# A tile's two row sends issued one behind the other, each pair behind the landing of the last

**Trace summary.** How to read it: one execution, slowest core, us unless ns; L and a number is a source line. 1 busy time by engine, 2 the same in 40 slices (tenths; PEclk the granted TensorE clock), 3 DMA queues, 4 the chain that set the end, 5 groups by cost and what they waited for, 6 DMA issues and landing times.

```text
span 416.9 us, 9170 instructions
## 1 busy us (share of the span) xinstructions
PE 336.5 (81%) x2646; PEld 275.1 (66%) x2646; DVE 258.2 (62%) x836; ACT 208.9 (50%) x480; POOL 204.4 (49%) x156
## 2 busy tenths in 40 slices
PE   1789999879739758338539998999999999999980
PEld 1667757666527446216317876888888888888870
DVE  5953656688736856439406675776666766666750
ACT  1554984867645555235105544555555555555540
POOL 5023810003755645715775554456655556655662
PEclk9999986998885965759757999999999999999995
DMA  7999398962731425533457998668776887674442
GB/s 144 307 337 377 124 406 337 383 222 72 260 131 54 145 100 133 190 68 100 138 106 94 150 149 115 89 98 117 102 106 93 114 103 101 97 90 50 55 49 30
DMA packets 82224, 61.86 MB, mean 148 GB/s; under 512 B 55799, under 2 KB 75800, under 8 KB 80736
## 3 DMA queue, kind: packets, MB, share of 16 engines
q1 hardware_dynamic: 68418, 42.65, 38.7%
q0 software_dynamic: 13760, 18.63, 26.4%
HBM read 15.76 MB, written 35.27 MB: 122 GB/s over the span
## 4 chain that ended last, share of the span: by engine, by line
PE 64%; DVE 10%; issue 9%; ACT 6%; another core or an unknown queue 5%; DMA 1%; POOL 1%; ACTq 0%; SPq 0%; DVEq 0%; POOLq 0%
PE bank L1679 22%; PE bank L1666 20%; PE bank L1560 3%; PE bank L1562 3%; PE bank L1546 2%; PE bank L1513 2%; PE bank L1420 2%; PE bank L1381 2%; PE bank L1411 2%; ACT reg_p L693 1%; DVE reg_h L1316 1%; POOL out L590 1%; PE bank L1500 1%; DVE reg_a L844 1%
## 5 line engine op out<-in xcount | busy, mean ns | idle before, releaser
L590 POOL DMA_INDIRECT out<-reg_h,meta x74 | 116.5, 1575 | 80.1 <-DVE reg_h L1322 36.4
L1666 PE MATMUL bank<-reg_z,w1s 128*128 128x256 f16 (+1 forms) x936 | 114.6, 273 | 15.0 <-ACT reg_a L784 9.2
L1679 PE MATMUL bank<-w2s,reg_h 128*128 x888 | 113.1, 278 | 10.4 <-issue 6.3
L569 POOL DMA_INDIRECT slot_rows<-reg_z,slots x64 | 65.2, 1019 | 93.5 <-DVE slots L1136 61.3
L1666 PEld LDWEIGHTS bank<-reg_z,w1s 128*128 x936 | 89.2, 99 | 29.1 <-issue 17.2
L1679 PEld LDWEIGHTS bank<-w2s,reg_h 128*128 128x128 f16 x888 | 87.6, 99 | 24.5 <-issue 13.1
L784 ACT ACTIVATE reg_a<-bank,b1s 128x256 f32<-128x256 f32 (+1 forms) x156 | 70.5, 462 | 51.2 <-PE bank L1666 21.5
L796 ACT ACTIVATE reg_h<-bank,meta 128x256 f32<-128x256 f32 x74 | 35.0, 473 | 76.6 <-PE bank L1679 59.0
L1322 DVE SCALAR_TENSOR_TENSOR reg_h<-reg_w,meta,reg_h 128x256 f32<-128x256 f32 x74 | 35.9, 485 | 57.8 <-ACT reg_h L796 47.3
L1316 DVE SCALAR_TENSOR_TENSOR reg_h<-reg_a,reg_h 128x256 f16<-128x256 f32 (+1 forms) x156 | 64.6, 414 | 5.4
L1314 DVE TENSOR_SCALAR reg_h<-reg_a 128x256 f16<-128x256 f32 (+1 forms) x156 | 46.0, 295 | 23.0 <-ACT reg_a L784 12.0
(11 more groups left out here) (228 smaller groups left out, 367.5 us busy)
## 6 DMA issues: line engine op xcount, KB each, us to landing
slot_rows<-reg_z SPq DMA_DIRECT2D x8, 1360.0 KB, 9.8
reg_h<-w SPq DMA_DIRECT2D x12, 512.0 KB, 9.3
out<-reg_p SPq DMA_DIRECT2D x8, 512.0 KB
reg_w<-w SPq DMA_DIRECT2D x4, 512.0 KB, 10.8
out<-reg_z SPq DMA_DIRECT2D x1, 1280.0 KB, 15.0
out<-reg_h,meta POOLq DMA_INDIRECT x74
reg_a<-inv_rows SPq DMA_DIRECT2D x6, 193.5 KB
reg_a<-masks SPq DMA_DIRECT2D x1, 1056.0 KB, 11.2
```

Of the source, the lines that this page charges most:

```text
L569: nc.gpsimd.indirect_dma_start(out=slot_rows, out_offset=bass.IndirectOffsetOnAxis(ap=slots[:, side, n:n + 1], axis=0), in_=x2w[:, n % RIN ...
L590: nc.gpsimd.indirect_dma_start(out=out.rearrange("t p c -> (t p) c"), out_offset=bass.IndirectOffsetOnAxis(ap=meta[:, p, s, 0:1], axis=0), ...
L1666: last = mm(bank[(0, 2, 3)[n % 3]][:, 0:rows_of(p)], w1s[:, wp, bass.ds(expert[p], 1), kt, j * P:(j + 1) * P].rearrange("p e c -> p (e c)" ...
L1679: last = mm(bank[4 + n % 4][:, 0:H], hT[:, p % 2, hp, f, s * P:(s + 1) * P], w2s[:, wp, bass.ds(expert[p], 1), f, :].rearrange("p e c -> p ...
```

**Starting point.**

- time, median of 3 runs: 417.58 us
- profiled execution: own time: 418.69 us
- profiled execution: span: 416.9 us
- mean granted TensorE clock: 0.887
- PE busy: 336.5 us (81%)
- DVE busy: 258.2 us (62%)
- ACT busy: 208.9 us (50%)
- POOL (GpSimd) busy: 204.4 us (49%)
- 64 sends, L569, on POOL: 65.2 us, 1019 ns each
- 74 adds, L590, on POOL: 116.5 us, 1575 ns each
- software DMA queue: 13,760 packets, 18.63 MB, 26.4% of 16 engines

**Task.**

```python
    # h = embedding + spectral features; h = h + local attention(layernorm(h))
    T = b * s                                   # 4096 tokens
    A = T * K                                   # K = 2 experts for each token
    cap = max(1, int(math.ceil(CF * A / E)))    # 1280 rows for each of E = 8 experts
    logits = xf @ router_w + router_b
    probs = jax.nn.softmax(logits, axis=-1)
    topk_p, topk_i = jax.lax.top_k(probs, K)
    topk_p = topk_p / jnp.clip(topk_p.sum(-1, keepdims=True), 1e-09)
    ...
    rank = jnp.arange(A) - starts[se]
    keep = rank < cap
    slot = jnp.where(keep, se * cap + rank, E * cap)
    buf = jnp.zeros((E * cap + 1, d), x.dtype).at[slot].set(xf[st])
    buf = buf[:-1].reshape(E, cap, d)
    h = jax.nn.gelu(jnp.einsum('ecd,edf->ecf', buf, w1) + b1[:, None, :], approximate=False)
    eo = jnp.einsum('ecf,efd->ecd', h, w2) + b2[:, None, :]
    ...
    out = jnp.zeros_like(xf).at[st].add(eo_flat[slot] * w)
```

**Patch.**

`send_rows` now takes both sides of a tile together. Before the pair of tile k of a chunk it waits until the k pairs ahead of it in this chunk have landed, on both semaphores. The number of sends, their data and their destinations stay as they were. No wait is put between the last pair of one chunk and the first of the next.

```diff
-            def send_rows(c, side):
+            def send_rows(c):
 
                 pool.wait_ge(slots_ready, c + 1)
-                for n in chunk_tiles(c):
+                for k, n in enumerate(chunk_tiles(c)):
                     pool.wait_ge(x_lo, n + 1)
-                    nc.gpsimd.indirect_dma_start(
-                        out=slot_rows,
-                        out_offset=bass.IndirectOffsetOnAxis(ap=slots[:, side, n:n + 1], axis=0),
-                        in_=x2w[:, n % RING, :], in_offset=None).then_inc((sent_low, sent_high)[side][c], 16)
+                    wait(pool, sent_low[c], 16 * k)
+                    wait(pool, sent_high[c], 16 * k)
+                    for side in range(2):
+                        sent = (sent_low, sent_high)[side][c]
+                        nc.gpsimd.indirect_dma_start(
+                            out=slot_rows,
+                            out_offset=bass.IndirectOffsetOnAxis(ap=slots[:, side, n:n + 1], axis=0),
+                            in_=x2w[:, n % RING, :], in_offset=None).then_inc(sent, 16)
 
             for c in range(len(CHUNKS)):
-                send_rows(c, 0)
-                send_rows(c, 1)
+                send_rows(c)
```

**Outcome.** New time over old: 1.0566, so slower.

The kernel after the change took 441.94 us (median of 10 runs, 439.74 to 447.2), the kernel before in the same runs 418.67 us (10 runs, 414.94 to 423.12). The ratio is 1.0566 with a 95% interval of 1.0513 to 1.062: slower, by about 23 us.

A forecast was written before the change was run, and what follows sets the result against it. The prediction took TensorE and the router's chain to set the pace before the change; slower sends would then delay unit 7 by 28 us. Added to 417.6 us, this gave 445 us, within 424 to 463 us.

The forecast's parts named there:

- The price of a pair: GpSimd's row sends: issue and landing wait make a pair of sends take 5.0 us instead of 2.5.
- the number of pairs that pay it: GpSimd's row sends: 32 pairs at 5.0 us take 160 us from 99.67 us, ending near 259 us instead of about 213.
- Unit 0 late, and hidden behind unit 7: Start of expert work: unit 0's matmuls come about 20 us later, a delay contained in unit 7's, not added to it.
- Unit 7: 28 us forecast: Unit 7's first matmul: load at 260 us plus 8 us gives 268 us against 239.56 us, so 28 us.
- TensorE runs at its old pace to the end: Units from unit 7 on: TensorE keeps its old pace, so the kernel's end moves from 417.6 to 445 us.
- the backlog of adds behind the sends: GpSimd after the sends: adds start near 260 us with a backlog that may hold the results' ring for some us.

**Why the prediction was right in direction and size, and where its steps missed.**

The change lets GpSimd issue the next tile's pair of row sends only when the last pair has landed. It was predicted at 445 us (424 to 463), slower; it took 441.94 us against 418.67 us. The 32 tiles are sent in 4 chunks of 8. The expert work is cut into units: unit 0 needs the sends of the first two chunks, unit 7 those of all four.

**Main cause: the latency of a landing, waited for 28 times, in a chain that ends in the load of unit 7.** GpSimd waited 70.7 us for landings of its own sends, the last send went out 38 us later, and unit 7 started 18.6 us later. With the waits taken out and the order kept, the kernel took 421.3 us, so the waits carry about 19 to 21 of the 23 us. With one more pair allowed under way it took 408.35 us: the same transfers, the same bytes, and most of the landing is covered by the next pair's issue; waits for landings fell to 13.2 us. What costs is that nothing is issued while a landing is waited for, not how much is moved.

**The price of a pair was right on average; the number of pairs that pay it was wrong.** The prediction took 2.77 us from the end of a send's issue to the next one, from an add late in the kernel, got 5.0 us for a pair, and charged it to all 32 pairs: 160 us, an end near 259 us. But a chunk's last pair is followed by no wait, so only 28 pairs pay it. At the prediction's own prices the sends take 28 x 5.0 + 4 x 2.5 = 150 us, which ends near 250 us. The trace of the change has the last issue ending at 250.57 us and the last landing at about 252 us. Its 28 pairs with a wait took 5.05 us each on average, and the 4 without one 2.2 to 2.9 us. The average hides a spread: where nothing else is busy GpSimd idles 2.26 us for a landing and a pair takes 4.5 us, but the first wait took 6.54 us, beside a load of 1,024 KB, and some later ones 3.4 to 4.5 us. That the price fell on the average of these was luck, since it was read from an add.

From issue to landing a send took 2.4 us at the median. The Trainium skill, DMA: Bandwidth & Descriptors, Anatomy of one DMA — SWDGE (gpsimd) path, gives a fixed cost of about 2.0 us for a DMA issued by GpSimd, most of it the receipt of the last write, plus bytes / 436e3 us. By that page a send of 128 rows of 1,088 bytes would land in an estimated 2.3 us; the trace agrees with its median of 2.4 us. The Trainium skill, Perfetto Trace Analysis, DMA Instruction — SWDGE (GPSIMD), says that the end in the profile is the end of descriptor generation, not of the data's movement. The trace agrees: the row shows 0.96 us, while the landing comes 2.4 us after its start.

**Unit 0 late, and hidden behind unit 7: right as far as it went.** It was to start 20 us late; it started 15 us late (182.34 against 167.31 us). That this delay would be contained in unit 7's and not add to it held: units 0 to 6 were finished at 229 us, and TensorE waited 29 us for unit 7's rows.

**Unit 7: 28 us forecast, 18.6 us measured.** This term was too large, in two parts. The landings ended 7 us earlier than forecast, by the miscounted pairs. And from the load's issue to the first matmul it took 5.7 us (252.41 to 258.14 us), not the 8 us read off unit 0 in the kernel before, where TensorE was at the router's matmuls until 166.5 us, just before unit 0's start at 167.31 us.

**"TensorE runs at its old pace to the end" failed too, the other way.** The prediction named the backlog of adds behind the sends and put no time on it. The units from unit 7 on lost 9.3 us of span. GpSimd begins the adds only at 250.88 us, with 14 of them waiting, and ScalarE may not reuse the ring of results until GpSimd has opened a unit: 15.0 us of ScalarE's waits, against 3.1 us in the kernel before. With those 14 adds left out this wait fell to 4.1 us and the stretch behind unit 7's start became 4.9 us shorter; the time fell only from 441.9 to 438.3 us, and the intervals of the two overlap. So the backlog is shown as the cause of that wait; what it is worth in time is not. TensorE's granted clock was also lower: 0.79 instead of 1.00 in the first 6.6 us behind its wait, where it did 64 matmuls instead of 80, and 0.70 from 270.6 to 282 us. The DMA engines were busier there too (1.40 against 0.94); whether this added to the loss is not shown. In the profiled execution the two missed terms (9.4 us too much, 9.3 us too little) nearly cancel, and that is why the sum came so near: this was luck.

**What the prediction did not see.** Units 0 to 6 have the same matmuls in every kernel, but from the first of them to unit 7 or to the wait for it they take:

| chunks 2 and 3 sent | kernel | units 0 to 6 |
|---|---|---|
| without waits | before | 72.3 us |
| without waits | the changed order, no waits | 74.2 us |
| without waits | waits in chunks 0 and 1 only | 67.5 us |
| two pairs under way | one more pair ahead | 65.2 us |
| pair by pair | the change | 46.8 us |
| pair by pair | waits in chunks 2 and 3 only | 47.5 us |
| pair by pair | the change without the early adds | 45.9 us |

With sends close behind one another TensorE, ScalarE and VectorE stand still in gaps that no semaphore of the profile explains. With the change these units took about 25 us less, and TensorE spent them on waiting for unit 7. This also is why the waits in chunks 0 and 1 alone, where unit 7's rows are not late, cost 13.6 us: those units took 67.5 us again and could not make up for unit 0's late start. I had forecast 408 to 420 us for it, from the 47 us of the change. Whether the close sends themselves hold the engines up, or something that changes with them, was not tried and stays open; so does why the kernel with two pairs under way ended 2.2% below the kernel before. Its trace shows where: unit 0 started at 162.8 us instead of 167.3 us, and units 0 to 6 took 7 us less.

The halves: the waits in chunks 0 and 1 alone cost 13.6 us, those in chunks 2 and 3 alone 15.0 us, together 28.6 us, and all of them 23.3 us. But each of the two kernels also has the changed order, which alone cost 4.4 us (421.33 against 416.88 us). Counted once it leaves 24.2 us, which cannot be told from 23.3 us, as the intervals reach some 2.5 us each way.

**What to carry to other kernels.**

A wait for the landing of a DMA just issued costs its whole latency each time, here at least 2.3 us of idle beside 2.2 us of issue for a pair, and 5.05 us for such a pair on average, as some landings took longer. Where the wait looked one pair further back, on a semaphore of its own for even and odd pairs, the waits shrank from 70.7 to 13.2 us and the kernel took 408.35 us. Count only the issues that do wait, then follow the last landing to the load that needs it and to the work queued behind the sends on the same engine, and put a time on both. A stage that gets faster gives nothing while its successor waits for something else: units 0 to 6 took 25 us less here, and the kernel was slower.

**What the runs showed of the hardware that was not expected.**

- 128 rows of 1,088 bytes written by an indirect DMA land 2.4 us after the start of their issue (median of 64), while issue alone allows one every 1.26 us.
- The same 7 units of matmuls took 46 to 47.5 us beside sends issued pair by pair and 65 to 74 us beside sends issued close together, in seven traces; the cause was not isolated.
- The order alone, a tile's two sends one behind the other with no waits, made the kernel about 1% slower (1.0053 to 1.0137).
